# A causal convolution's current-token tap and bias, moved to ScalarE

## The diff under test

ACT makes two operations of each product: the copy to `pre`, as before, and `xc = product x (weight of the current token) + bias`, straight from the PSUM bank. The bank is counted as read after the second one; a new semaphore, `pre_copied`, counts the first. DVE and POOL make the three taps that are left, each added to `xc`. The wait for the matmuls that read the `xc` of the sequence before moves to ACT ahead of its new operation (POOL keeps its own too), and in the first sequence ACT's first copy also waits for DVE's halving of the taps and the biases (`setup["dve"]` 5 in place of 3).

```diff
+TAPS = DC - 1
...
                     if b == 0 and k == "bc":
-                        act.wait_ge(setup["dve"], 3)
+                        act.wait_ge(setup["dve"], 5)
...
                         if of >= 0:
-                            act.wait_ge(sems[conv_by(was, of)], taps_at(was, of, DC))
-                        act.copy(pre[:, i % PRE, DC - 1:], bank(stg, b)[:, :]).then_inc(read(stg, b), 1)
+                            act.wait_ge(sems[conv_by(was, of)], taps_at(was, of, TAPS))
+                        act.copy(pre[:, i % PRE, DC - 1:], bank(stg, b)[:, :]).then_inc(sems["pre_copied"], 1)
+                        last = latest([("gb", C - 1), ("xt", C - 1), ("inter", C - 1)], b - 1)
+                        act.wait_ge(full(last, b - 1), full_at(last, b - 1))
+                        act.activation(xc[:, stg[1], :], bank(stg, b)[:, :], ACT.Identity, bias=cb[:, stg[1]:stg[1] + 1], scale=cw[:, stg[1], DC - 1:DC]).then_inc(read(stg, b), 1)
...
                 def conv(b, mt):
                     src = pre[:, mt_order(mt) % PRE, :]
-                    last = latest([("gb", C - 1), ("xt", C - 1), ("inter", C - 1)], b - 1)
-                    dve.wait_ge(full(last, b - 1), full_at(last, b - 1))
                     dve.wait_ge(read(("bc", mt), b), read_at(("bc", mt), b))
-                    dve.tensor_scalar(xc[:, mt, :], src[:, 0:S], cw[:, mt, 0:1], cb[:, mt:mt + 1], ALU.mult, ALU.add).then_inc(sems["conv_dve"], 1)
-                    for j in range(1, DC):
+                    dve.wait_ge(sems["pre_copied"], at("pre_copied", b, mt_order(mt) + 1))
+                    for j in range(DC - 1):
                         dve.wait_ge(sems["conv_dve"], taps_at(mt, b, j))
                         dve.scalar_tensor_tensor(xc[:, mt, :], src[:, j:j + S], cw[:, mt, j:j + 1], xc[:, mt, :], ALU.mult, ALU.add).then_inc(sems["conv_dve"], 1)
...
                     pool.wait_ge(read(("bc", mt), b), read_at(("bc", mt), b))
-                    pool.tensor_scalar(xc[:, mt, :], src[:, 0:S], cw[:, mt, 0:1], cb[:, mt:mt + 1], ALU.mult, ALU.add).then_inc(sems["conv_pool"], 1)
-                    for j in range(1, DC):
-                        pool.wait_ge(sems["conv_pool"], DC * n + j if j > 1 else DC * n)
+                    pool.wait_ge(sems["pre_copied"], at("pre_copied", b, mt_order(mt) + 1))
+                    for j in range(DC - 1):
+                        pool.wait_ge(sems["conv_pool"], TAPS * n + j)
                         pool.tensor_scalar(tap[:, :, :].rearrange("p k i -> p (k i)"), src[:, j:j + S], cw[:, mt, j:j + 1], 0.0, ALU.mult, ALU.add).then_inc(sems["tap_product"], 1)
-                        pool.wait_ge(sems["conv_pool"], DC * n + j)
-                        pool.wait_ge(sems["tap_product"], (DC - 1) * n + j)
+                        pool.wait_ge(sems["tap_product"], TAPS * n + j + 1)
                         pool.tensor_tensor(xc[:, mt, :], xc[:, mt, :], tap[:, :, :].rearrange("p k i -> p (k i)"), ALU.add).then_inc(sems["conv_pool"], 1)
```

More of the change, by code:

```diff
@@ L356, in build @@
         PER = dict(
+            pre_copied=CT,
             x_loaded=16, ctx_loaded=16, mask_loaded0=16, mask_loaded1=16, stats=C, mean_var=C, var_eps=2, rstd=1, normed=C, ln_x=C, residual=1,
@@ L452, in taps_at @@
         def taps_at(mt, b, taps):
-            return DC * conv_nth(mt, b) + taps if b >= 0 else 0
+            return TAPS * conv_nth(mt, b) + taps if b >= 0 else 0
         with nc.allow_non_contiguous_dma("vectors of weights, once"), nc.Block() as block:
@@ L542, in m @@
                         sp.wait_ge(full(last, b), full_at(last, b))
-                        sp.wait_ge(sems["conv_dve"], DC * sum(len(conv_split(i)[1]) for i in range(B)))
-                        sp.wait_ge(sems["conv_pool"], DC * sum(len(conv_split(i)[0]) for i in range(B)))
+                        sp.wait_ge(sems["conv_dve"], TAPS * sum(len(conv_split(i)[1]) for i in range(B)))
+                        sp.wait_ge(sems["conv_pool"], TAPS * sum(len(conv_split(i)[0]) for i in range(B)))
                         sp.dma_start(w_f, t["w_f"].rearrange("(k p) t e -> p k t e", p=P)).then_inc(step["f_w"], 16)
@@ L958, in silu @@
                 def silu(b, mt):
-                    act.wait_ge(sems[conv_by(mt, b)], taps_at(mt, b, DC))
+                    act.wait_ge(sems[conv_by(mt, b)], taps_at(mt, b, TAPS))
                     act.wait_ge(sems["silu"], at("silu", b, mt_order(mt) - 1))
```

## The computation

```python
zxbcdt = u @ in_proj_w.T
z, xBC, dt = jnp.split(zxbcdt, [D_INNER, D_INNER + CONV_DIM], axis=-1)
xBC = jnp.transpose(xBC, (0, 2, 1))
xBC = jax.lax.conv_general_dilated(xBC, conv_w[:, None, :], window_strides=(1,),
          padding=[(D_CONV - 1, 0)], feature_group_count=CONV_DIM, ...)
xBC = jax.nn.silu(jnp.transpose(xBC, (0, 2, 1)) + conv_b)
x, Bm, Cm = jnp.split(xBC, [D_INNER, D_INNER + NGROUPS * D_STATE], axis=-1)
```

## The kernel as it stood

| | before |
|---|---|
| time of the runs, median (lowest to highest) | 1237.2 us (1236.61 to 1237.75), 3 runs |
| span of the profiled execution | 1230.4 us |
| PE busy | 1123.4 us (91%) |
| DVE busy | 1008.8 us (82%) |
| ACT busy | 780.5 us (63%) |
| POOL busy | 640.0 us (52%) |
| mean granted clock of TensorE, share of full | 0.984 |

### Its profile

One profiled execution on the slowest core, in us unless ns is written; L12 is line 12 of the kernel. 1 busy time (PEld: TensorE's weight loads), 2 busy tenths in 40 slices (PEclk: granted clock), 3 DMA queues, 4 the chain that ended last, 5 costly groups with the idle time before them and its releaser, 6 DMA issues. The chain is left out here.

```text
span 1230.4 us, 29926 instructions
## 1 busy us (share of the span) xinstructions
PE 1123.4 (91%) x10292; PEld 833.1 (68%) x10292; DVE 1008.8 (82%) x2536; ACT 780.5 (63%) x1452; POOL 640.0 (52%) x561
## 2 busy tenths in 40 slices
PE   4578999999999999999999999999999999987797
PEld 2346677777777677777777676767877676765554
DVE  5867888888879887888878887888788887878686
ACT  2224776767776677667676676767566676677532
POOL 4563576337832584446742783457542783330376
PEclk9789999999999999999999999999999999999999
DMA  7053105400523024400631034301431033252013
GB/s 213 0 120 83 49 10 143 125 27 27 129 83 91 27 71 95 134 6 27 155 94 54 27 94 100 110 9 59 122 96 52 27 86 77 71 163 95 14 33 139
DMA packets 101812, 96.52 MB, mean 78 GB/s; under 512 B 17341, under 2 KB 76992, under 8 KB 100896
## 3 DMA queue, kind: packets, MB, share of 16 engines
q1 hardware_dynamic: 92912, 76.42, 20.9%
q0 software_dynamic: 6528, 17.57, 6.3%
q10 hardware_dynamic: 2224, 0.62, 0.2%
HBM read 71.49 MB, written 27.26 MB: 80 GB/s over the span
## 5 line engine op out<-in xcount | busy, mean ns | idle before, releaser
L1005 ACT ACTIVATE T<-T,nmx 128x512 f32<-128x512 f32 x512 | 369.3, 724 | 203.0 <-DVE nmx L1411 200.3
L1411 DVE CUSTOM_DVE_ANT_0 T<-ps,am 128x512 f32<-128x512 f32 x512 | 348.2, 685 | 83.2 <-PE ps L557 80.9
L753 PE MATMUL pt<-ident,T 128*128 128x128 f32 x2048 | 310.7, 274 | 19.0 <-ACT PT L967 18.0
L753 PEld LDWEIGHTS pt<-ident,T 128*128 128x128 f32 x2048 | 247.2, 141 | 96.3 <-issue 40.4
L557 PE MATMUL ps<-k_st,q_st 128*128 128x512 f32 x512 | 258.2, 505 | 10.1 <-DMA q_st<-q_d 9.6
L967 ACT COPY PT<-pt 128x512 f32<-128x512 f32 x352 | 201.9, 574 | 16.7 <-PE pt L753 16.6
L1500 POOL TENSOR_TENSOR dmask<-triu,dA 128x1024 fp32r<-128x1024 f32 x64 | 133.2, 2147 | 49.8 <-DVE dA L1207 49.7
L772 PE MATMUL po<-PT,va 128*17 128x128 f32 x4096 | 137.8, 275 | 16.0 <-issue 8.3
L772 PEld LDWEIGHTS po<-PT,va 128*17 128x17 f32 x4096 | 102.5, 97 | 39.5 <-issue 38.2
L1538 POOL TENSOR_TENSOR rr<-se,nhalf 128x1 f32<-128x1 f32 x32 | 21.3, 664 | 204.9 <-DVE se L1293 194.2
L1475 POOL TENSOR_TENSOR xc<-xc,ygT 128x512 f32<-128x512 f32 x90 | 119.0, 1322 | 13.4
(11 more groups left out here) (231 smaller groups left out, 1974.0 us busy)
## 6 DMA issues: line engine op xcount, KB each, us to landing
k_st<-k_d SPq DMA_DIRECT2D x256, 64.0 KB, 2.2
q_st<-q_d SPq DMA_DIRECT2D x256, 64.0 KB, 2.4
am<-in_mask SPq DMA_DIRECT2D x8, 1024.0 KB, 5.5
k_d<-kp SPq DMA_DIRECT2D x32, 256.0 KB, 2.6
am<-in_adj POOLq DMA_DIRECT2D x8, 1024.0 KB, 10.7
q_d<-qp SPq DMA_DIRECT2D x128, 64.0 KB, 1.6
xio<-in_x SPq DMA_DIRECT2D x8, 512.0 KB, 4.5
xio<-in_ctxT SPq DMA_DIRECT2D x8, 512.0 KB, 4.1
```

The lines of the kernel that those rows point to most:

```text
L753: ins = pe.transpose(pt[u % 2][:, kt * P:(kt + 1) * P], T[:, u % RING, kt * P:(kt + 1) * P], ident[:, :])
L1005: act.activation(T[:, u % RING, :], T[:, u % RING, :], ACT.Exp, bias=nmx[:, u % RING:u % RING + 1], scale=-1.0).then_inc(sems["probs"], 1)
L1411: dve.tensor_tensor_reduce(T[:, u % RING, :], ps[(a * UNITS + u) % S_BANKS][:, :], ams[a % 2][:, qt, :], -1.0, 3e38, ALU.add, ALU.min, nmx ...
```

## Expected

The prediction took PE to bound the long middle. It took 2 us off for the start and another 1 us off in the middle, giving 1234.2 us, with a range of 1228 to 1241 us.

## On the chip

The kernel now needs 0.55% less time.

The changed kernel took 1230.76 us (1230.39 to 1231.45, 4 runs) beside 1236.9 us (1236.38 to 1237.75, 4 runs): 6.1 us less, a ratio of 0.9945, 95% interval 0.9929 to 0.9961.

A forecast was written before the change was run, and what follows sets the result against it.

The forecast's parts named there:

- PE bounds the middle, and its idle time comes from single waits.: Long middle: PE is busy 91% of the span and bounds the kernel; its small idle time comes from many single waits.
- What reaches the end is mostly the start: First sequence, one chain through DVE where PE waited 7.0 us for `dA`: 2 us off the time.
- The 3.5 to 4.4 us of first taps: Start: DVE work removed, from four of its first taps lying there, the last 2.12 us long.
- In the middle the shorter chains and the extra work nearly cancel: Middle: shorter DVE chains against extra ACT work in front of the probabilities; another 1 us off.
- The price of ScalarE's operation: All convolutions: each of 48 operations added to ACT takes 0.72 us, 34.8 us in all.
- The delay of PE's second product: Start: ACT's longer hold of the bank delays PE's second product, and the step from `dt`, by about 0.7 us.
- What VectorE loses: Whole run: the change removes 18 first taps of 0.548 us from DVE, 9.9 us.
- The way to the other side: ACT's in-order list lengthens PE's 18.0 us of copy waits, about 1241 us; slower by over 0.2% had chance 0.25.

The follow-up runs named there:

- GpSimd's tiles alone: Against the kernel before, ScalarE makes the current-token tap and bias only for GpSimd's 30 tiles, VectorE's 18 staying as before: 1236.2 us, ratio 0.9962.
- second profile of the kernel before: The kernel before, unedited, profiled again on the chip of the other runs: 1237.53 us, ratio 0.9992, span 1233.6 us.

## Looking back

### Why the prediction was right about the direction, and wrong about the place

The prediction gave 1234.2 us, within 1228 to 1241 us and faster; measured were 1230.76 us. It held the time and had the larger part of the gain in the wrong stage; that the range held is partly luck, since the 2 us it took from the start did not show and the 1 us it took from the middle was about 6.

**The main cause.** In the long middle, beside each convolution of sequences three to eight, VectorE reached one row maximum of attention late, 2.2 us behind the product that PE makes at that point, because its convolution and a cast stood ahead of the maximum in its list. PE then waited 0.63 us for the copy of the turned probabilities, and each such place cost it 0.79 to 0.94 us. The change brings the maximum to 1.18 us, and the loss is gone: 5.1 us in the six places. A similar place beside the second sequence's convolution, where PE had waited 1.54 us for VectorE's copy, gives 1.3 us net. Together that is 6.4 us, and 6.1 us were measured. A single pair of traces shows less, 4.9 us from the first unit of attention to the last sequence, because two waits for transfers of the queries (0.62 and 0.94 us more) stood against it there. That VectorE's length is the cause in the six places was shown by putting back one operation of 0.42 us ahead of that maximum with everything else left changed: the wait returned, at 0.25 us, in all six, PE's turn came 0.41 us later, and the kernel took 1235.72 us beside 1237.79 us of the kernel before (a ratio of 0.9986, 0.9965 to 1.0007, where the whole change has 0.9945). The place beside the second sequence is less clear: with such an operation put back ahead of both of VectorE's tiles it brought 0.4 in place of 1.3 us, but there it is two subtractions of VectorE that took 3.00 in place of 2.13 us, and what makes them longer was not tested by itself.

**PE bounds the middle, and its idle time comes from single waits.** Right. The gain came from such waits.

**"What reaches the end is mostly the start": 2 us.** This step failed. VectorE's lead came as forecast, `dA` 3.3 us earlier, and was gone at the next link: GpSimd's `dmask` started at 42.86 us, before 42.43 us, since GpSimd's own convolution began later, held by ScalarE's sixth copy. With the first sequence left as before, the kernel kept the gain: a ratio of 0.9948 (0.9926 to 0.9969) beside 0.9945. These intervals alone would not exclude 2 us; but the places in the middle sum to 6.4 us and account for the 6.1 us without the start. The 3.5 to 4.4 us of first taps that the prediction counted there were also too many: the fourth, of 2.12 us, began at 42.87 us, after `dA` (42.16 us), so only 2.2 us lay ahead of it.

**"In the middle the shorter chains and the extra work nearly cancel": 1 us.** This term was mis-sized: it is about 6 us (6.4 us by the traces). I weighed sums over the run (9.9 us off VectorE, 34.8 us onto ScalarE) and did not look for the waits of PE that came back in each sequence. The 18.0 us of waits for ScalarE's copies, which I took as a danger, held most of the gain: VectorE's lateness, further up the chain (maximum, probabilities, turn, copy), caused six of them.

**The price of ScalarE's operation: 0.72 us.** Near: 0.784 us. The delay of PE's second product was rightly seen too: `dt`'s first step on VectorE came at 23.20 in place of 22.37 us, 0.8 us for the forecast 0.7 us.

**What VectorE loses: 9.9 us by medians.** Too small: its busy time fell by 22.5 us. The median of a first tap hid the slow ones: in the trace before, the 14 of sequences two to eight took 12.8 us in all, where 14 medians are 7.7 us.

**The way to the other side, ScalarE's longer list delaying what PE waits for.** It did not come about: PE's wait for those copies fell to 12.9 us. ScalarE had idle time in front of the late probabilities: with GpSimd's tiles alone, which adds 30 operations to ScalarE, ScalarE still stood idle for 1.8 us in front of the same probabilities, and the time was no longer than before (1236.2 us beside 1238.82 us).

**What stays open.** Why the two subtractions of VectorE beside the second sequence's convolution ran shorter. And the start: the same code began attention at 109.2 us in one execution and at 113.1 us in another, more than any effect of the change there.

### What to carry to other kernels

Where one engine bounds a pipeline, look for a wait of it that comes back in every round, and follow it up to the engine whose list was late; work taken off that list just ahead of the late operation is worth its length until the wait is gone, and work taken off elsewhere may be worth nothing, as the operation added 11 us ahead cost nothing at the six places here. A sum of busy times does not show this, and the median of a group hides operations that run slower beside another engine. When two kernels issue the same instructions in the same order, lay one engine's instructions side by side and look for the places where the distance jumps; and profile the old kernel twice before explaining a difference of 2 us.

### What the runs showed of the hardware

A VectorE cast of 128x256 took 0.28 us alone, 0.71 to 0.85 us when it began in the middle of a GpSimd addition over 128x512, and 0.33 to 0.35 us when it began 0.2 us before the addition's end; a VectorE first tap of 128x512 took 1.40 to 1.42 us when it began 0.15 us into such an addition and 0.55 us alone. The Trainium skill, "SBUF — State Buffer", section "Who interferes with whom", says that casts and `tensor_scalar` of VectorE can, when their operands meet certain conditions, take a port pair shared with GpSimd, and that of the two engines the one that issues second stands until the first is done. The trace agrees for the cast: GpSimd's addition ran from 422.10 to 423.36 us, and the cast that began at 422.77 us ended at 423.51 us, 0.15 us behind it. It agrees for the first tap: in the second profile of the kernel before, GpSimd's addition ran from 549.06 to 550.33 us, and the tap that began at 549.19 us ended at 550.61 us, 0.28 us behind it.

The start's length differs between executions of the same code, by 3.9 us, and with it the stretches at the lower clock of TensorE (0.5 of full, 1.2 GHz). The mean granted clock and the busy times (PE, PEld, DVE, ACT, POOL) of 40 to 60 and 60 to 80 us in the second profile of the kernel before:

```profile
40.00:60.00 20.00, 12.16 (x27) 7.16 (x27) 16.07 (x30) 5.13 (x10) 8.87 (x8) 0.51 0.00 0
60.00:80.00 20.00, 16.00 (x54) 11.04 (x55) 11.67 (x17) 3.89 (x8) 10.41 (x8) 0.74 0.45 133
```

In its first profile the clock was 0.58 and 0.83 there. Ahead of it PE had been busy 5.2 of the 10 us from 30 to 40 us in the first profile. Whether the clock alone makes the 3.9 us was not tested.
